# Second stage: rank products moved behind the query and key products, placement behind the reciprocals, scatters in front of Pool's work on centred rows

### What does this kernel compute?

```python
h = _layernorm(x, axis=-1) * (1 + cb) + sb
x = x + gb * _L0_ffn_ref(h, ...)

def _L0_ffn_ref(x, ...):
    y = _layer_norm(x + _mha(x, Wqkv, bqkv, Wo, bo), g1, be1)   # 4 heads of 32, sequences of 16 (the batch axis)
    z = _layer_norm(y + _moe(y, Wg, W1, b1, W2, b2), g2, be2)
    return z

def _moe(x, ...):
    logits = xf @ Wg.T
    idx = jnp.argmax(logits, axis=-1)          # one of 8 experts for each of 8192 rows
    for e in range(E):
        m = (idx == e)[:, None].astype(xf.dtype)
        h = jax.nn.relu(xf @ W1[e] + b1[e])
        out = out + m * (h @ W2[e] + b2[e])
```

### What does the change do?

Three moves, with no change to any operation: in TensorE's program the rank products go from the front of the step to behind the query and key products, and the ring's order follows; in VectorE's program the placement (ranks, carry, slot) goes behind the softmax sums and reciprocals; in Pool's program the four scatters go in front of the work on centred rows.

```diff
@@ -798,7 +798,7 @@
 
     order = []
     for s in range(FIRST, LAST):
-        order += [w for w in (("rk", s - 6), ("t1", s), ("q", s), ("k", s), ("pt", s - 2), ("v", s), ("t3", s - 5),
+        order += [w for w in (("t1", s), ("q", s), ("k", s), ("rk", s - 6), ("pt", s - 2), ("v", s), ("t3", s - 5),
                               ("lg", s - 5), ("wo", s - 3)) if 0 <= w[1] < NQ]
     r_use = {w: n for n, w in enumerate(order)}
     emptied = {"t1": s_he, "q": s_qe, "k": s_ke, "pt": s_pe, "v": s_ve, "t3": s_ye, "lg": s_le, "wo": s_u, "rk": s_rkd}
@@ -861,6 +861,16 @@
                     t = pp[u % 2][:, :, :].rearrange("p h (j k) -> p (h j) k", j=4)
                     pool.tensor_tensor(t, t, ri[u % 2][:, :].unsqueeze(2).to_broadcast([P, 16, 32]), ALU.mult)\
                         .then_inc(s_nm, 1)
+                u = s - 6
+                if quad(u):
+                    pool.wait_ge(s_sl, u + 1)
+                    pool.wait_ge(s_cy, u + 1)
+                    pool.wait_ge(s_c0, u + 1)
+                    pool.wait_ge(s_fl, u + 1)
+                    for t in range(4 * u, 4 * u + 4):
+                        pool.indirect_dma_start(out=xs_d[:, :], out_offset=bass.IndirectOffsetOnAxis(
+                            ap=slot[:, t:t + 1].bitcast(U32), axis=0), in_=rr[:, t, :], in_offset=None,
+                            bounds_check=NE * STR - 1, oob_is_err=False).then_inc(s_sca, 16)
                 u = s + 2
                 if quad(u):
                     v = h2[u % 7][:, :, :]
@@ -873,16 +883,6 @@
                                        gg[:, 0:1, :].to_broadcast([P, 4, C]), ALU.add).then_inc(s_c0, 1)
                     pool.wait_ge(s_h2, 2 * u + 1)
                     pool.tensor_tensor(v, v, modp[:, 0:C].unsqueeze(1).to_broadcast([P, 4, C]), ALU.add).then_inc(s_h2, 1)
-                u = s - 6
-                if quad(u):
-                    pool.wait_ge(s_sl, u + 1)
-                    pool.wait_ge(s_cy, u + 1)
-                    pool.wait_ge(s_c0, u + 1)
-                    pool.wait_ge(s_fl, u + 1)
-                    for t in range(4 * u, 4 * u + 4):
-                        pool.indirect_dma_start(out=xs_d[:, :], out_offset=bass.IndirectOffsetOnAxis(
-                            ap=slot[:, t:t + 1].bitcast(U32), axis=0), in_=rr[:, t, :], in_offset=None,
-                            bounds_check=NE * STR - 1, oob_is_err=False).then_inc(s_sca, 16)
 
         @blk.tensor
         def _(pe):
@@ -900,16 +900,6 @@
             pe.wait_ge(s_do, 9)
             pe.wait_ge(s_ao, 2)
             for s in range(FIRST, LAST):
-                u = s - 6
-                if quad(u):
-                    pe.wait_ge(s_oh, u + 1)
-                    dst = bank("rk", u)
-                    for j in range(5):
-                        o = dst[:, j * NE:(j + 1) * NE]
-                        for i in range(min(j, 3) + 1):
-                            ins = pe.matmul(o, trb[:, 0:P] if i == j else trb[:, P:2 * P], oh[u % 2][:, i, :],
-                                            start=(i == 0), stop=(i == min(j, 3)))
-                    ins.then_inc(s_r, 1)
                 u = s
                 if quad(u):
                     pe.wait_ge(s_h2, 2 * u + 2)
@@ -938,6 +928,16 @@
                     pe.wait_ge(s_he, u + 1)
                     for kind, o in (("q", 0), ("k", C)):
                         pe.matmul(bank(kind, u)[:, :], wf[:, o:o + C], hT[u % 2][:, :], start=True, stop=True).then_inc(s_r, 1)
+                u = s - 6
+                if quad(u):
+                    pe.wait_ge(s_oh, u + 1)
+                    dst = bank("rk", u)
+                    for j in range(5):
+                        o = dst[:, j * NE:(j + 1) * NE]
+                        for i in range(min(j, 3) + 1):
+                            ins = pe.matmul(o, trb[:, 0:P] if i == j else trb[:, P:2 * P], oh[u % 2][:, i, :],
+                                            start=(i == 0), stop=(i == min(j, 3)))
+                    ins.then_inc(s_r, 1)
                 u = s - 2
                 if quad(u):
                     pe.wait_ge(s_nm, u + 1)
@@ -1128,6 +1128,15 @@
                                           X[h][:, 0:P].rearrange("p (j k) -> p j k", j=4),
                                           mx[:, 4 * h:4 * h + 4].unsqueeze(2).to_broadcast([P, 4, 32]),
                                           ALU.subtract).then_inc(s_dd, 1)
+                u = s - 1
+                if quad(u):
+                    dve.wait_ge(s_ex, u + 1)
+                    dve.tensor_reduce(sums[:, :], pp[u % 2][:, :, :].rearrange("p h (j k) -> p (h j) k", j=4), AX.X, ALU.add)\
+                        .then_inc(s_sm, 1)
+                    dve.wait_ge(s_sm, u + 1)
+                    if u >= 2:
+                        dve.wait_ge(s_nm, u - 1)
+                    dve.reciprocal(ri[u % 2][:, :], sums[:, :]).then_inc(s_ri, 1)
                 u = s - 6
                 if quad(u):
                     k = ring("rk", u)[:, 0:5 * NE].rearrange("p (j e) -> p j e", e=NE)
@@ -1142,15 +1151,6 @@
                     dve.wait_ge(s_pl, 3 * u + 3)
                     dve.wait_ge(s_rkd, u + 1)
                     dve.tensor_copy(slot[:, 4 * u:4 * u + 4], top1[:, :]).then_inc(s_sl, 1)
-                u = s - 1
-                if quad(u):
-                    dve.wait_ge(s_ex, u + 1)
-                    dve.tensor_reduce(sums[:, :], pp[u % 2][:, :, :].rearrange("p h (j k) -> p (h j) k", j=4), AX.X, ALU.add)\
-                        .then_inc(s_sm, 1)
-                    dve.wait_ge(s_sm, u + 1)
-                    if u >= 2:
-                        dve.wait_ge(s_nm, u - 1)
-                    dve.reciprocal(ri[u % 2][:, :], sums[:, :]).then_inc(s_ri, 1)
                 u = s + 3
                 if quad(u):
                     dve.wait_ge(s_xq[u % 3], 16 * (u // 3 + 1))
```

### Where does the old version spend its time?

One profiled execution on the slowest core, in us unless ns is written; L12 is line 12 of the kernel. 1 busy time (PEld: TensorE's weight loads), 2 busy tenths in 40 slices (PEclk: granted clock), 3 DMA queues, 4 the chain that ended last, 5 costly groups with the idle time before them and its releaser, 6 DMA issues. The chain is left out here.

```text
span 1387.7 us, 50780 instructions
## 1 busy us (share of the span) xinstructions
PE 1165.8 (84%) x18130; PEld 980.4 (71%) x18130; DVE 921.1 (66%) x4149; ACT 931.8 (67%) x3439; POOL 883.6 (64%) x693
## 2 busy tenths in 40 slices
PE   4999999999999999999999964876667836777771
PEld 2788888888888888888888863655555726666661
DVE  6778777777777777777776723465553433678885
ACT  2888988888888899888888864654444312444441
POOL 3777777777778777777777637756664560244554
PEclk9999999999999999999999997987777755999996
DMA  5766666666666666566566623111111136661000
GB/s 179 210 149 163 166 156 152 164 162 152 163 162 155 162 162 166 147 167 164 147 162 152 160 77 112 34 40 63 63 48 48 49 114 199 177 163 55 24 29 17
DMA packets 101447, 174.68 MB, mean 126 GB/s; under 512 B 19006, under 2 KB 55617, under 8 KB 100944
## 3 DMA queue, kind: packets, MB, share of 16 engines
q1 hardware_dynamic: 94800, 154.61, 43.3%
q0 software_dynamic: 6400, 16.82, 3.4%
HBM read 31.86 MB, written 24.68 MB: 41 GB/s over the span
## 5 line engine op out<-in xcount | busy, mean ns | idle before, releaser
L583 POOL TENSOR_TENSOR qk<-mm,sw 128x1024 f32<-128x1024 f32 x128 | 303.9, 2374 | 120.2 <-DMA sw<-mm 120.0
L667 ACT ACTIVATE pr<-sm,mn 128x96 f32<-128x96 f32 x1024 | 368.5, 370 | 0.3 <-DVE mn L503 0.3
L491 DVE TENSOR_TENSOR mm<-bank,cos 128x512 f32<-128x512 f32 x256 | 175.3, 685 | 172.4 <-PE bank L341 169.6
L589 POOL TENSOR_TENSOR pr<-pr,ri 128x768 f32<-128x768 f32 x128 | 188.2, 1470 | 76.6 <-DVE ri L512 74.6
L667 ACT ACTIVATION_READ_ACCUMULATOR pr<-sm,mn 128x1 f32 x1024 | 202.0, 197 | 0.0
L503 DVE CUSTOM_DVE_ANT_0 sm<-bank,msk 128x96 f32<-128x96 f32 x1024 | 192.0, 252 | 5.3 <-PE bank L365 5.3
L492 DVE TENSOR_TENSOR mm<-bank,sin 128x512 f32<-128x512 f32 x256 | 174.0, 680 | 0.0
L1361 ACT ACTIVATE hx<-bank,b1t 128x128 f32<-128x128 f32 x288 | 81.2, 368 | 99.3 <-PE bank L1302 55.2
L381 PE MATMUL bank<-pT,vw 96*64 96x64 f32 x4096 | 147.5, 225 | 0.0
L1273 POOL DMA_INDIRECT out<-ox,rr x72 | 76.1, 1057 | 109.9 <-DVE ox L1438 93.4
L351 PEld LDWEIGHTS bank<-wo,ot 128*128 128x128 f32 x1024 | 133.4, 191 | 14.2 <-ACT ot L676 3.2
(11 more groups left out here) (202 smaller groups left out, 2510.3 us busy)
## 6 DMA issues: line engine op xcount, KB each, us to landing
sw<-mm SPq DMA_DIRECT2D x512, 128.0 KB, 2.4
vw<-vn SPq DMA_DIRECT2D x128, 192.0 KB, 2.6
vw<-vn SPq DMA_DIRECT2D x128, 128.0 KB, 2.4
rr<-sorted_scratch SPq DMA_DIRECT2D x72, 192.5 KB, 2.7
vw<-vn SPq DMA_DIRECT2D x96, 64.0 KB, 2.2
xt<-in_x SPq DMA_DIRECT2D x16, 256.0 KB, 4.6
x_scratch<-x SPq DMA_DIRECT2D x16, 256.0 KB, 2.7
xq<-x_scratch SPq DMA_DIRECT2D x16, 256.0 KB
```

The costliest lines, as they stand in the source:

```text
L491: dve.tensor_tensor(mm[s % 2][:, 0, j, :], PJ[u % 2][:, :], cos[:, :], ALU.mult)
L583: pool.tensor_tensor(qk[i % 2][:, :, 32:], mm[i % 2][:, 0, :, :], sw[i % 2][:, :, :], ALU.add)\
L589: pool.tensor_tensor(t, t, ri[i % 2][:, :].unsqueeze(2).to_broadcast([P, 8, WK]), ALU.mult)\
L667: ins = act.activation(pr[i % 2][:, h, p, :], ms_[i % 2][:, h, p, :], ACT.Exp, scale=-1.0, bias=mn[i % 2][:, h, p:p + 1], accum_out=sums[i ...
```

### How fast was the old version?

| | |
|---|---|
| time, median of 3 runs | 1394.78 us (1387.36 to 1395.29) |
| profiled execution: time, span | 1389.84 us, 1387.7 us |
| mean granted TensorE clock | 0.923 |
| busy: PE, PEld, DVE, ACT, POOL | 84%, 71%, 66%, 67%, 64% |
| 960 to 1000 us, busy of 40: PE, DVE, ACT, POOL | 27.99, 19.59, 17.05, 24.15 us |
| 960 to 1000 us: granted clock, DMA share | 0.76, 0.19 |

### What did the forecast say?

No engine was taken as full: each step of about 18 us was a loop of waits. 1394.8 us less about 18 us from the wait, and a few more for less disturbed issue, gave 1373 us, range 1348 to 1391.

### Did it help?

Faster: a run takes 3.3% less time than it did.

The changed kernel takes 1347.94 us (median of 9 runs, 1341.17 to 1351.01) against 1391.83 us for the kernel before (10 runs): a ratio of 0.9674, with a 95% interval of 0.9648 to 0.97. It is 44 us faster, more than forecast (1373 us), and it lies 0.1 us under the low end of the forecast range.

The account below looks back on a forecast made before the run.

Parts of the forecast that it names:

- The direction: Whole kernel: faster by over 1% at 0.62, within 1% at 0.31, slower by over 1% at 0.07.
- The wait before the rank products: Head of TensorE's step: waiting for VectorE's one-hot choices, 2.4 us each; worth 24 us at most, 15 to 20 expected.
- Most likely the attention products inherit the slow issue, and the 4 us a step only change place.: TensorE beside the moved scatters: the 128 attention products, now 1.29 us, become slow instead of the score products; no gain.
- its other branch: TensorE's attention products beside the moved scatters: if they slip through in time, up to another 40 us go.
- The two terms: TensorE's steps: about 18 us from the wait before the rank products, a few more from issue less disturbed by scatters.
- Pool can bear the delay: Pool's centred rows may come later: it idles 5.8 us a step, and TensorE reads the rows two steps later.
- The way to slower: Starved attention products push logits into Pool's delayed work, VectorE's sums come late; ten steps gain a microsecond each: 1405 us.

### Why was the prediction half right?

The main cause: in the kernel before, TensorE's wait for the one-hot choices started its step at the very moment at which Pool began its four scatters, so that the 128 small score products ran beside scatters in eight steps in a row and took 5.7 us instead of 1.3 us. The change takes the wait away and starts the scatters elsewhere, and the scatters now run mostly beside larger products and catch only part of the small ones: over nine steps the score products take 2.8 us on average where they took 5.3 us, and the attention products 1.9 us in both kernels. With the scatters taken out from beside the steps, the kernel before needs 13.7 us a step instead of 18.7 and the kernel after 12.6 instead of 13.7: 3.9 of the 5.0 us that a step gained on average are scatter time that no longer strikes. Read along TensorE's own program, each piece with the idle time in front of it, the same 5.0 us are 2.5 us of score products, 2.1 us of waiting for the choices and 0.9 us of query and key products, less 0.5 us that other pieces take longer. The two readings differ because the length of a wait is not what its end gains: without scatters the kernel before waits 1.9 us a step for the choices, and the whole change gains only 1.1 us there.

- **The direction was right.** The forecast was 1373 us and 62% for faster by over 1%; the kernel takes 1347.94 us against 1391.83 us. The gain is 44 us, where the forecast said about 18 us and a few more.
- **The wait before the rank products was put at 2.4 us in each of ten steps, 24 us at most and 15 to 20 us likely.** This term was mis-sized because the wait was priced as idle time. With the rank products and the placement moved and the scatters left, the kernel gained 32 us. With the wait alone put back into that kernel 25 us of these were lost again (1361.08 to 1386.5 us), and the score products of all quads from 6 to 13 were slow again (5.3 to 6.0 us, where half of them had been at 1.3 us). Of the 2.8 us a step that this pair of moves gained, 1.1 us remain when no scatters run beside the steps. A wait does two things: it idles an engine, and it sets what runs beside what; here the second was worth more.
- **"Most likely the attention products inherit the slow issue, and the 4 us a step only change place."** This is the step that failed for the change as a whole, and it is exactly what the scatters do when they are moved alone: then the attention products take 7.0 us for ten quads, the score products 1.3 to 1.5 us, and the kernel gains 0.3% (1388.73 us).
- **What let the attention products through was not forecast.** With both moves the attention products finish before the scatters begin in 7 of 8 cases from 900 to 1020 us: the scatters start 1.4 to 1.8 us behind the start of the attention products, and with the scatters moved alone 0.66 to 0.69 us. The wait for the choices is not the difference, as it is gone in both (all but once with the scatters moved alone). In four of the seven cases Pool, done with the normalisation, waits for the placement, which the change put behind the reciprocals. Without that wait the scatters would have started 0.3 to 0.7 us behind the start of the attention products; this is an estimate, with 0.17 us from the end of the normalisation to the first scatter as in the steps without such a wait. In the other three cases Pool began the normalisation late. The forecast had this only as its other branch, "if they slip through in time, up to another 40 us go", and did not say what would decide it; that the moved placement helped the attention products through was luck. Over half of that branch came, some 23 us in nine steps by the lengths of the score products, and the time ended 25 us under the forecast. The kernel before already had attention products of 6.9 us beside scatters, in quads 12 and 13, which the forecast did not look at.
- **The two terms were added as if independent.** The rank products and the placement moved alone gave 32 us, the scatters moved alone 4 us, all together 44 us. The wait sets when the products run, the scatters set when they run slowly. The moved placement on VectorE was always tried together with the moved rank products; its own share was not measured.
- **That Pool can bear the delay was right.** Its idle of 52 us in nine steps in front of the normalisation and the centred rows is down to 3.0 us, and TensorE's waits show none for centred rows. Where Pool now waits, 6.1 us in nine steps, it is in front of the scatters for the placement, and that wait does good, as said above.
- **The way to slower did not come.** It needed starved attention products that push the logits into Pool's work on centred rows. The attention products starved in one step between 900 and 1020 us (21.7 us long, from 979.67 to 1001.40 us), yet even there the choices were done at 1000.29 us, before TensorE's next transposes at 1001.40.
- **TensorE's clock rose with it.** The granted clock, a mean of its levels of 1.2 and 2.4 GHz, is 0.77 of full speed over the nine steps before (906 to 1076 us) and 0.85 after (901 to 1026 us). The query and key products of one quad take 1.98 to 3.78 us, and their sum went from 30.2 to 23.3 us in nine steps. The pauses of the score products are not all that lowers the clock: in the kernel before without scatters, where no such pause is left, these query and key products still take 2.15 to 3.78 us. What the clock alone gave was not tried.

What remains open is why a scatter slows TensorE. The trace puts the pauses to issue, 0.4 to 0.5 us after every few small products and up to 1.2 us for the last of them, until 0.8 to 0.9 us after the end of the fourth scatter. Plain writes of the same bytes from SyncE at over 300 GB/s did not do it (score products 1.5 to 2.0 us), so the bytes on the DMA engines alone are not the reason. The kind of the scatters' packets is not needed either, since the pauses begin before any packet of a scatter moves. With the scatters moved alone two pauses lie ahead of the first packet in each of the nine scatter groups from 900 to 1060 us (Pool's first issue at 966.43 us, pauses from 966.59 to 967.78 us, first packet at 968.10 us). In the slow step of the kernel after, two pauses end at 991.47 and 992.22 us, and from 990.89 us, where Pool's first issue begins, to 992.54 us no packet starts on any DMA queue (TensorE's rows, then the DMA queues in that stretch):

```profile
991.47 0.23 PE L972 MATMUL bank<-fpt,fv 32*32 32x32 f32 x2 [0.41 <-issue]
992.22 0.27 PE L972 MATMUL bank<-fpt,fv 32*32 32x32 f32 x4 [0.52 <-issue]
```

```profile
DMA packets 0, 0.00 MB, mean 0 GB/s; under 512 B 0, under 2 KB 0, under 8 KB 0
```

So the pauses go with Pool's work to issue an indirect DMA; by which way that work holds up TensorE stays open.

The Trainium skill, in "Runtime: NRT & Kernel Launch", section Instruction fetch mechanics, says that TensorE's instructions are streamed in blocks of 16 KiB over a DMA queue of their own and that a block's edge is mostly hidden. The trace agrees on the blocks (149 packets and 2.44 MB on the instruction queue, 16.4 KB each); whether late blocks make the pauses no run here shows. One such packet moved beside the score products of 977.91 to 983.65 us in the kernel before, which paused six times.

The Trainium skill's "DMA: Bandwidth & Descriptors", section SWDGE vs HWDGE vs iDMA, says that Pool writes the descriptors of its DMAs into SBUF itself, while those of SyncE come from hardware. That fits the two lengths of the score products, 5.7 us beside Pool's scatters and at most 2.0 us beside SyncE's writes; whether the descriptors are the reason was not tried.

### What carries over to other kernels?

Before a wait is priced by its length, look at what its end sets going on other engines: here a wait of 2.4 us held TensorE until the moment at which another engine's disturbance began. When a disturbance is to be moved, find the start of both sides in the timeline to a few tenths of a microsecond: with the scatters 0.66 us behind the start of the attention products the gain stayed at 4 us, and 1.4 us or more let these products slip through. And test two moves singly before their terms are added.

### What did the runs show of the hardware?

- Four indirect DMAs of Pool, 1.0 us each with 0.3 us between, slow a stream of 32x32 products on TensorE from 1.3 us for 128 to 5.7 to 7.0 us, wherever the stream stands (score or attention products). The pauses can begin 0.2 us after the first scatter starts (966.43 to 966.59 us with the scatters moved alone), 1.5 us before its first packet moves (968.10 us), and they end 0.8 to 0.9 us after the last scatter.
- The same rows and bytes as plain writes from SyncE, over 300 GB/s beside the products, cost them at most 0.7 us.
- A VectorE operation on 128x32 elements took 0.19 us alone and mostly 1.0 to 1.3 us beside Pool's elementwise work on 128x512; all 27 of these operations from 900 to 1060 us in the kernel before ended within 0.1 us of the end of one of Pool's. Beside scatters they took 0.19 to 0.27 us.
